# The last block's tokens placed into the expert slots by a matrix product instead of a fetch

## What was changed

- Logits of the last block: its rows minus their mean, not yet scaled, are turned and multiplied by the gate weights; `route` multiplies the logits by the row's scale and adds the gate's bias. ScalarE, not VectorE, copies the turned rows. GpSimd, not VectorE, forms the last block's normalised rows.
- First five tiles (experts 0 and 1): they are fetched once blocks 0 to 14 are scattered, before the last block's scatter. VectorE compares the last block's slot numbers with a table of 1 to 640, which gives a matrix of zeros and ones; a product of the last block's rows with it adds them to the turned tiles in PSUM. `keep_clock(28)` becomes `keep_clock(6)`.
- The other fifteen tiles are fetched after the last scatter as before.
- In the expert loop the next expert's first product comes ahead of the turning of the next five tiles, and ScalarE's `gate_exps` come later.
- The nan rule takes three operations ahead of the select-copy instead of four, so six operations on an output tile instead of seven.

```diff
-            fetch(xe, 0, 3, 0, C, ld_xe[0])
-            fetch(xe, 3, 5, 0, C, ld_xe[1])
-            fetch(xe, 5, 10, 0, C, ld_xe[2])
+            sp.wait_ge(h_used, T)
+            for i in range(2):
+                sp.wait_ge(scattered[i], 16 * (NB // 2 - i))
+            fetch(xe, 0, PLACED, 0, C, ld_xe[0])
+            sp.wait_ge(scattered[1], 16 * NB // 2)
+            fetch(xe, 5, 10, 0, C, ld_xe[1])
             fetch(xr, 0, 10, C, REC, ld_xr[0])
...
+                if i == NB - 1:
+                    pool.wait_ge(xn_ready, NB)
+                    pool.wait_ge(ld_xe[0], 16)
                 nc.gpsimd.indirect_dma_start(xbuf_d, ...
...
-            keep_clock(28, 3)
+
+            def place_slots():
+
+                pe.wait_ge(ld_xe[0], 16)
+                for k in range(PLACED):
+                    nc.tensor.matmul(bank(4 + k // 3, k % 3 * P, (k % 3 + 1) * P), xe[:, k, :], c_("ident"),
+                                     start=(k % 3 == 0), stop=False)
+                keep_clock(6, 3)
+                pe.wait_ge(xn_ready, NB)
+                for i in range(2):
+                    pe.wait_ge(place_ready, i + 1)
+                    n = (3 - i) * P
+                    nc.tensor.matmul(bank(4 + i, 0, n), rec[(NB - 1) % 2][:, 0:C], place[:, 3 * i * P:3 * i * P + n],
+                                     start=False, stop=True).then_inc(xeT_done, 1)
...
             pe.wait_ge(ld_w, 32)
             pe.wait_ge(misc_read, misc_uses(END))
-            turn_slots(0)
+            place_slots()
             first_product(0)
             for e in range(NE):
+                if e + 1 < NE:
+                    first_product(e + 1)
                 if e % 2 == 0 and e + 2 < NE:
                     turn_slots(e // 2 + 1)
-                if e + 1 < NE:
-                    first_product(e + 1)
                 second_product(e)
...
                 link(nc.vector.bn_aggr(mv[:, :], stats[:, :]))
+                if p == NB - 1:
+                    nc.vector.tensor_scalar(pm[:, 0:C], r[:, C:2 * C], mv[:, 0:1], None, ALU.subtract).then_inc(centred, 1)
                 link(nc.vector.tensor_scalar(sv[:, :], mv[:, 1:2], 1e-5, 0.5, ALU.add, ALU.mult))
...
-                if p == NB - 1:
-                    nc.vector.tensor_scalar(r[:, 0:C], r[:, C:2 * C], mv[:, 0:1], sy[:, :], ALU.subtract,
-                                            ALU.mult).then_inc(xn_ready, 1)
...
+                    link(nc.vector.scalar_tensor_tensor(lg, bank(7, NH, NH + NE), sy[:, :], c_("gateb"), ALU.mult, ALU.add))
+                    link(nc.vector.tensor_reduce(mx[:, :], lg, AX, ALU.max))
...
                 dve.sem_inc(slot_ready, 1)
+                if p == NB - 1:
+                    dve.wait_ge(ld_count, 16)
+                    for i in range(2):
+                        a = slice(3 * i * P, 3 * i * P + (3 - i) * P)
+                        nc.vector.tensor_scalar(place[:, a], count[:, a], slot[:, :], None,
+                                                ALU.is_equal).then_inc(place_ready, 1)
                 link(nc.vector.scalar_tensor_tensor(osum[:, :], oha, ohw[:, :], osum[:, :], ALU.is_equal, ALU.add))
                 dve.sem_inc(misc_read, 1)
...
-                    nc.vector.tensor_scalar(high[:, 0:n, :], y, FLT_MAX, 1e4, ALU.is_gt, ALU.mult)
-                    link(nc.vector.tensor_scalar(low[:, 0:n, :], y, -FLT_MAX, -1e4, ALU.is_lt, ALU.mult))
+                    link(nc.vector.tensor_scalar(clip[:, 0:n, :], y, -1e4, 1e4, ALU.max, ALU.min))
                     nc.vector.tensor_scalar(good[:, 0:n, :], y, 0.0, 0.0, ALU.mult, ALU.is_equal)
-                    link(nc.vector.tensor_tensor(fill[:, 0:n, :], high[:, 0:n, :], low[:, 0:n, :], ALU.add))
+                    link(nc.vector.scalar_tensor_tensor(fill[:, 0:n, :], y, 0.0, clip[:, 0:n, :], ALU.min, ALU.max))
                     link(nc.vector.copy_predicated(fill[:, 0:n, :], good[:, 0:n, :], y))
```

More of the change, by code:

```diff
@@ L49 @@
 NOWHERE = 1e6
+PLACED = 5
 HL = L // 2
@@ L53 @@
 BIG = 1e30
-FLT_MAX = float(np.finfo(np.float32).max)
 SCALE = float(HD) ** -0.5
@@ L299, in misc_uses, with program @@
     return n + sum(phase_step(p, k) < t for p in range(NB) for k in (8, 9, 10))
-def program(nc, cst_d, xT_d, x_d, top_d, inner_d, bottom_d, w1_d, w2_d, b2_d, xbuf_d, out_d):
+def program(nc, cst_d, xT_d, x_d, top_d, inner_d, bottom_d, w1_d, w2_d, b2_d, count_d, xbuf_d, out_d):
     with ExitStack() as ctx:
@@ L339, in program @@
         o += TILES * C
-        high, low, fill, good = (front[:, o + i * 3 * C:o + (i + 1) * 3 * C].rearrange("p (n c) -> p n c", n=3)
-                                 for i in range(4))
+        clip, fill, good = (front[:, o + i * 3 * C:o + (i + 1) * 3 * C].rearrange("p (n c) -> p n c", n=3)
+                            for i in range(3))
         good = good.bitcast(U32)
-        assert o + 12 * C <= DEPTH * QPG * L
+        assert o + 9 * C <= DEPTH * QPG * L
         back = sb("back", [P, NH * (KEYS[TOP] + KEYS[INNER]) + 5 * NG * PW])
@@ L361, in program @@
         o += TILES * C
+        count = back[:, o:o + PLACED * P]
+        o += PLACED * P
+        place = back[:, o:o + PLACED * P]
+        o += PLACED * P
         assert o <= size
@@ L438, in program @@
         scattered = [sem(f"scattered{i}") for i in range(2)]
-        ld_xe, ld_xr = [sem(f"ld_xe{i}") for i in range(4)], [sem(f"ld_xr{i}") for i in range(2)]
+        centred, place_ready, ld_count = sem("centred"), sem("place_ready"), sem("ld_count")
+        ld_xe, ld_xr = [sem(f"ld_xe{i}") for i in range(3)], [sem(f"ld_xr{i}") for i in range(2)]
         xeT_done, xeT_ready = sem("xeT_done"), sem("xeT_ready")
@@ L529, in _ @@
                     sp.dma_start(b2w, b2_d.rearrange("p (n c) -> p n c", n=TILES)).then_inc(ld_b2, 16)
+                    sp.dma_start(count, count_d).then_inc(ld_count, 16)
                 store(i)
-            sp.wait_ge(h_used, T)
-            for i in range(2):
-                sp.wait_ge(scattered[i], 16 * NB // 2)
             def fetch(to, lo, hi, c0, c1, done):
@@ L538, in fetch @@
                 sp.dma_start(to[:, lo:hi, :], src).then_inc(done, 16)
-            fetch(xe, 0, 3, 0, C, ld_xe[0])
-            fetch(xe, 3, 5, 0, C, ld_xe[1])
-            fetch(xe, 5, 10, 0, C, ld_xe[2])
+            sp.wait_ge(h_used, T)
[4 more added lines that the diff above has]
+            fetch(xe, 5, 10, 0, C, ld_xe[1])
             fetch(xr, 0, 10, C, REC, ld_xr[0])
-            fetch(xe, 10, TILES, 0, C, ld_xe[3])
+            fetch(xe, 10, TILES, 0, C, ld_xe[2])
             fetch(xr, 10, TILES, C, REC, ld_xr[1])
@@ L652, in _ @@
                 p = query_block(t, 6)
-                if p is not None and p < NB - 1:
+                if p is not None:
                     normed(p)
@@ L1000, in turn_normed @@
             def turn_normed(t, p):
-                pe.wait_ge(xn_ready, p + 1)
+                if p < NB - 1:
+                    pe.wait_ge(xn_ready, p + 1)
+                else:
+                    pe.wait_ge(centred, 1)
                 misc_free(t)
-                nc.tensor.transpose(bank(7, 3 * P, 4 * P), rec[p % 2][:, 0:C], c_("ident")).then_inc(misc_done, 1)
+                nc.tensor.transpose(bank(7, 3 * P, 4 * P), rec[p % 2][:, 0:C] if p < NB - 1 else pm[:, 0:C],
+                                    c_("ident")).then_inc(misc_done, 1)
             def logits(t, p):
@@ L1106, in _ @@
                         turn_main(p, half)
-            keep_clock(28, 3)
+            def place_slots():
[10 more added lines that the diff above has]
+                                     start=False, stop=True).then_inc(xeT_done, 1)
             def turn_slots(q):
-                if q:
-                    pe.wait_ge(ld_xe[2 if q == 1 else 3], 16)
-                    pe.wait_ge(xeT_ready, 2 * q)
+                pe.wait_ge(ld_xe[1 if q == 1 else 2], 16)
+                pe.wait_ge(xeT_ready, 2 * q)
                 for k in range(5):
-                    if q == 0 and k in (0, 3):
-                        pe.wait_ge(ld_xe[k // 3], 16)
                     last = nc.tensor.transpose(bank(4 + k // 3, k % 3 * P, (k % 3 + 1) * P), xe[:, 5 * q + k, :],
@@ L1265, in soften_main, with centred_out @@
                 nc.scalar.activation(pm[:, lo:L], pm[:, lo:L], ACT.Exp, bias=nmin[:, :], scale=-1.0).then_inc(pm_ready, 1)
+            def centred_out(t):
+                act.wait_ge(misc_done, misc_uses(t + 1))
+                nc.scalar.activation(xnT[:, :], bank(7, 3 * P, 4 * P), ACT.Copy).then_inc(misc_read, 1)
             for t in range(END):
@@ L1269, in _ @@
                     hidden_units(t)
+                if query_block(t, 8) == NB - 1:
+                    centred_out(t)
                 if t == 0:
@@ L1305, in _ @@
             rectified(0)
-            gate_exps(0)
             for e in range(NE):
+                if e + 1 < NE:
+                    rectified(e + 1)
                 if e % 2 == 0 and e + 2 < NE:
                     turned_slots(e // 2 + 1)
```

(13 more changed lines are left out.)

## The computation

```python
t = t + _L1_attn_ref(_ln_t(t), ...)
# _L1_ffn_ref(_ln_t(t), ...):
logits = x @ gate_w + gate_b
probs = jax.nn.softmax(logits, axis=-1)
idx = jnp.argmax(probs, axis=-1)
prb = jnp.take_along_axis(probs, idx[:, None], axis=1)[:, 0]
one_hot = jax.nn.one_hot(idx, E, dtype=jnp.float32)
pos = (jnp.cumsum(one_hot, axis=0) * one_hot).sum(-1).astype(jnp.int32) - 1
kept = pos < C
buf = jnp.zeros((E, C, D), dtype=h.dtype).at[idx, pos_safe].set(x, mode='drop')
hmid = jax.nn.relu(jnp.einsum('ecd,edf->ecf', buf, w1) + b1[:, None, :])
ybuf = jnp.einsum('ecf,efd->ecd', hmid, w2) + b2[:, None, :]
y_tok = ybuf[idx, pos_g] * (prb * kept)[:, None]
y = jnp.nan_to_num(y, nan=0.0, posinf=10000.0, neginf=-10000.0)
```

## Where the time went without the edit

| what | value |
| --- | --- |
| time, median of 3 runs | 670.28 us (670.21 to 670.32) |
| time of the profiled execution | 668.23 us |
| span of the profiled execution | 666.4 us |
| TensorE busy | 540.0 us, 81% of the span |
| VectorE busy | 487.6 us, 73% |
| ScalarE busy | 578.6 us, 87% |
| GpSimd busy | 484.2 us, 73% |
| mean granted TensorE clock | 0.964 of full speed |

### Profiler output for the unedited kernel

How to read it: one execution, slowest core, us unless ns; L and a number is a source line. 1 busy time by engine, 2 the same in 40 slices (tenths; PEclk the granted TensorE clock), 3 DMA queues, 4 the chain that set the end, 5 groups by cost and what they waited for, 6 DMA issues and landing times.

```text
span 666.4 us, 12523 instructions
## 1 busy us (share of the span) xinstructions
PE 540.0 (81%) x4580; PEld 270.4 (41%) x4580; DVE 487.6 (73%) x1381; ACT 578.6 (87%) x416; POOL 484.2 (73%) x584
## 2 busy tenths in 40 slices
PE   9999879998989889986877867676686767787992
PEld 6666533343444344443322312222131222357872
DVE  4777667869897977786678987687868768732466
ACT  4777599999999999999999999999999999950540
POOL 1004688978989768969989998888889888710565
PEclk9999998999999889999988999999989999997998
DMA  8700100000000000006200000000000000003300
GB/s 316 238 1 2 64 1 25 40 1 5 10 5 10 5 0 15 10 5 245 100 0 13 14 1 13 10 5 9 4 13 1 13 8 6 11 4 92 85 23 32
DMA packets 14108, 24.32 MB, mean 36 GB/s; under 512 B 1296, under 2 KB 11058, under 8 KB 13024
## 3 DMA queue, kind: packets, MB, share of 16 engines
q1 hardware_dynamic: 12640, 20.63, 9.0%
q0 software_dynamic: 1408, 2.91, 1.3%
HBM read 16.79 MB, written 7.37 MB: 36 GB/s over the span
## 4 chain that ended last, share of the span: by engine, by line
PE 32%; issue 22%; ACT 21%; DVE 18%; POOL 5%; DVEq 0%; POOLq 0%; ACTq 0%
ACT front L1247 18%; PE ps L959 7%; DVE front L1536 3%; PE ps L750 3%; PE ps L1127 3%; POOL front L623 3%; PE ps L1131 3%; PE ps L798 2%; PE ps L779 2%; PE ps L996 2%; PE ps L1019 2%; DVE back L1351 2%; DVE back L1378 1%; PE ps L789 1%; POOL x_one L600 1%
## 5 line engine op out<-in xcount | busy, mean ns | idle before, releaser
L1247 ACT ACTIVATE front<-front 128x4096 f32<-128x4096 f32 (+1 forms) x125 | 418.5, 3394 | 1.3 <-POOL front L623 0.7
L623 POOL TENSOR_SCALAR front<-k,q 128x1024 f32<-128x1024 f32 (+1 forms) x424 | 387.0, 930 | 44.7 <-PE ps L959 36.9
L959 PE MATMUL ps<-front,cst 128*32 128x512 f32 x2032 | 254.2, 621 | 72.6 <-ACT front L1247 65.6
L1536 DVE TENSOR_SCALAR front<-ps,q 128x512 f32<-128x512 f32 x218 | 188.3, 902 | 19.9 <-PE ps L959 16.6
L959 PEld LDWEIGHTS ps<-front,cst 128*32 128x32 f32 x2032 | 55.3, 112 | 188.2 <-issue 97.6
L1173 ACT ACTIVATE back<-back,mn 128x320 f32<-128x320 f32 (+1 forms) x128 | 62.6, 540 | 9.6 <-DVE mn L1351 9.6
L1351 DVE CUSTOM_DVE_ANT_0 back<-ps,back 128x320 f32<-128x320 f32 (+1 forms) x128 | 54.0, 469 | 10.3 <-PE ps L750 8.9
L1568 DVE COPY ptm<-ps 128x512 f32<-128x512 f32 x31 | 21.4, 691 | 37.6 <-PE ps L985 35.9
L1235 ACT ACTIVATE front<-k,q 128x1024 f32<-128x1024 f32 (+1 forms) x50 | 45.9, 950 | 2.0 <-DVE k L1638 2.0
L570 POOL TENSOR_TENSOR lnw<-lny,lnh 128x4 f32<-128x4 f32 (+1 forms) x9 | 1.8, 197 | 57.1 <-DVEq L1511 51.8
L750 PE MATMUL ps<-conv 32*128 32x320 f32 (+1 forms) x256 | 38.4, 472 | 1.6 <-DVE mn L1351 1.3
(11 more groups left out here) (155 smaller groups left out, 695.6 us busy)
## 6 DMA issues: line engine op xcount, KB each, us to landing
back<-in_w SPq DMA_DIRECT2D x2, 2048.0 KB, 11.0
xbuf<-rec SPq DMA_DIRECT2D x1, 2720.0 KB, 21.5
back<-in_top SPq DMA_DIRECT2D x2, 1024.0 KB, 5.9
back<-in_bottom SPq DMA_DIRECT2D x2, 1024.0 KB, 9.1
front<-xbuf SPq DMA_DIRECT2D x2, 720.0 KB, 7.3
back<-in_inner SPq DMA_DIRECT2D x1, 1280.0 KB, 9.8
back<-in_b SPq DMA_DIRECT2D x1, 1280.0 KB, 15.8
xT<-in_xT SPq DMA_DIRECT2D x4, 256.0 KB, 5.4
```

The costliest lines, as they stand in the source:

```text
L623: last = nc.gpsimd.tensor_scalar(ring[u % DEPTH][:, at + lo:at + hi], k4[:, img * L + k0 + lo:img * L + k0 + hi], q4[:, m:m + 1], 1.0, ALU ...
L959: last = nc.tensor.matmul(bank(to)[c * U:(c + 1) * U, :], c_("wa", U - QPG - QPG * row, 2 * U - QPG - QPG * row), ring[t % DEPTH][:, at:at ...
L1247: last = nc.scalar.activation(ring[t % DEPTH][:, 0:to], ring[t % DEPTH][:, 0:to], ACT.Tanh)
L1536: last = nc.vector.tensor_scalar(ring[u % DEPTH][:, at + lo:at + keys], ps[:, base + k0 + lo:base + k0 + keys], q4[:, m:m + 1], None, ALU.add)
```

## Expected

The last block's chain to the first expert was taken as the bound: first expert near 612.4 instead of 616.29 us (3.9 us less), plus 0.3 us for one operation less, sum 4.2 us; forecast 666.2 us, 80% range 663.9 to 668.6.

## On the chip

Run time stayed within half a per cent, down by 0.39%.

| what | before | after |
| --- | --- | --- |
| time, median of 6 runs | 670.33 us (670.21 to 670.47) | 667.37 us (665.92 to 668.56) |
| ratio after to before | | 0.9961, 95% interval 0.9944 to 0.9978 |
| time and span of the profiled execution | 668.23 and 666.4 us | 666.21 and 664.4 us |

What follows compares the result with a forecast made beforehand.

Steps and rivals of the forecast that it cites:

- the experts wait for the last scatter and its fetch: Last block before the change: one chain from normalising through scatter and fetch back, with the experts starting at 616.29 us.
- Logits from centred rows give 0.9 us to the slot numbers: Last block's routing: turn, copy and gate product leave the chain, so the slot stands at about 606.0 instead of 606.90.
- The placing starts near 607.1: After the two comparisons (some 0.7 us), VectorE's last read of the bank, which the placing waits for, comes near 607.1.
- The 22 instructions ahead of the placing product: TensorE's ten turning and twelve clock-keeping instructions, at 7 a us, take 3.2 us, to 610.3.
- The placing product up to 1.4 us, the copy 0.5: Ahead of the first expert: the 384-column product takes up to 1.4 us, ScalarE's copy 0.5; first expert near 612.4.
- Tiles 5 to 9 and the later exponentials cost nothing: Early expert loop: tiles land near 613.5, before two first products finish at 617; exponentials and bias weighing end near 621.
- The end moves with the experts: TensorE is busy without a break from the first expert, so starting 3.9 us earlier moves the end by nearly that.
- One operation less gives 0.3 us at the end: Expert 5's output ahead of the last sends: one operation less gives 0.3 us, the spacing of these operations.
- The strongest way to slower: TensorE's gap between counts and placing keeps 1.2 GHz some 13 us more, costing 6.5 us: 672.6 us; slower chance 0.04.

## Review

### Why the prediction was right in its direction, and its gain 1.1 us too large

The prediction was 666.2 us, 4.1 us less than before; measured were 667.37 us, 2.96 us less, inside its range of 663.9 to 668.6. Its picture of what held the kernel before was wrong, but the sum started from the first expert's own time in the trace, so this didn't enter. The number came near partly by luck: one term was 1.83 us too small, and three others that were off the other way gave 1.05 us of it back.

**The main cause.** The experts start sooner. Counted from the start of the last attention product (from here on "the mark"), the first expert product came after 19.92 us before and comes after 16.81 us now, and the end of the span 2.78 us sooner. What held it before was not the last scatter and the fetch of its tiles, which had landed 2.7 us earlier (near 612.7 us, against a turning that began at 615.39), but 56 idle instructions of TensorE, meant to keep TensorE's clock, which took 9.34 us because two thirds of that time went at 1.2 GHz. With that run cut to 36 and nothing else changed, the first expert came 2.24 us sooner and the kernel took 667.84 us, against 669.40 beside it. The logits from centred rows, with nothing else changed, gave 2.64 us there: 1.43 because the idle run began sooner, and 1.21 because the clock came back 3.4 us sooner and the run was shorter. The placing with the early fetch, the new loop order and the idle run of 12 instructions, but without the centred rows, gave 2.40 us; the placing with the long idle run was not tried. All of it together gave 3.11 us. The parts don't add, because each shortens the same stretch and TensorE's own work at 1.2 GHz is what is left of it. With centred rows and the idle run cut to 36, and no placing, it was 3.66 us, so the placing isn't what brings the gain. (That kernel took 666.22 us, against 670.19 beside it.) The change without its own 12 idle instructions gave 5.14 us and took 665.10 us, against 669.40 beside it: the placing is worth something, and the idle products ahead of it hid that.

**Before the change, the experts wait for the last scatter and its fetch: wrong.** The idle run ended later than the fetch, as said above. TensorE waited for the tiles (1.02 us) only in the kernel with centred rows and the idle run cut to 36.

**Logits from centred rows give 0.9 us to the slot numbers: right, too small.** They gave 1.42 us (10.53 to 9.11 us after the mark). Route (the choice of each token's expert) started 1.23 us sooner and took 0.21 us longer. The rest is the counts (the products from which the slot numbers come), which took 1.00 us before, since the clock fell as they began, and take 0.58 us now, ahead of the fall.

**The placing starts near 607.1: right.** It started at 607.54, in a trace whose mark is 0.78 us later: 10.39 us after the mark, against the 10.73 of the prediction.

**The 22 instructions ahead of the placing product (ten that turn the five tiles, twelve idle ones) take 3.2 us: this is the step that failed.** They took 5.03 us, and the prediction's whole shortfall at the first expert (0.78 us) and more lies here. The 3.2 came from the 7 instructions counted in a window of 1 us. An instruction that lies across the edge of two windows is counted in both: in the kernel before, nine windows from 606 to 615 us count 73, where at most 58 ran (the 56 idle ones and the last two of the counts). By starts, one idle instruction takes 2.56 / 12 = 0.213 us at 1.2 GHz, and a turning one 0.248 us. At full clock 16 idle ones took 1.98 us (from 592.53), 0.124 each, so an instruction costs 1.7 times as much at 1.2 GHz. The 3.2 us are 0.145 each, nearer to the full clock than to the half clock that the prediction itself named. The Trainium skill, "TensorE: Matmul & The Clock Gate", Part 1 (the HAM clock gate), states that back-to-back matmuls of 128 columns start 106.7 ns apart at 1.2 GHz and 55.6 ns at 2.4 GHz. This trace doesn't agree with the sizes for these float32 instructions, 213 and 124 ns, and the measurement decides; it agrees in that the half clock nearly doubles them (1.7 times).

**The placing product up to 1.4 us, the copy 0.5: partly right.** The product took 0.82 us, since the clock came back while it ran; the copy took 0.50. The prediction's own terms, 607.1, 3.2, 1.4 and 0.5, add up to 612.2 and not to its 612.4; the 0.2 us stand in its sum without a name, and the handovers took 0.07. With 0.34 us gained ahead of the placing and 0.13 in handovers, this sums: -0.34 + 1.83 - 0.58 - 0.13 = +0.78 us, the first expert at 16.81 instead of 16.03 us after the mark.

**Tiles 5 to 9 and the later exponentials cost nothing: right for the tiles, partly right for the exponentials.** TensorE turned those tiles at 618.4 straight after two first products, with no idle time. GpSimd's weighing of the bias, which needs the exponentials, ran from 620.66 to 624.48 and didn't end near 621, and VectorE's first weighing at 622.46 waited 2.04 us for it. Counted from the mark it was 1.64 us sooner than before, and not 3.11. The next one, at 626.27, was 2.98 us sooner, so this was made up at once.

**The end moves with the experts: nearly right.** From the first expert to expert 5's weighing it took 32.57 us and before 32.16: 0.41 us given back. In a second trace of the same kernel it took 33.31 us, so 1.15 us was given back there, and the 0.41 is one draw. The timeline of the kernel after shows one place:

```profile
635.51 2.32 PE L1148 MATMUL ps<-front,back 128*128 128x320 f32 x8
...
638.48 1.78 ACT L1323 ACTIVATE front<-ps,cst 128x320 f32<-128x320 f32 x4 [5.24 <-PE ps L1148]
...
640.13 0.78 ACT L1316 ACTIVATE front<-ps 128x384 f32<-128x384 f32 x2
...
640.69 2.42 PE L1148 MATMUL ps<-front,back 128*128 128x320 f32 x8 [0.53 <-ACT front L1316]
```

ScalarE starts expert 5's relu at 638.48, long after TensorE began the products at 635.51. In the new order the copy of the turned tiles stands behind that relu, and TensorE waits 0.53 us for it at 640.69. Before, ScalarE was late at the same place (it took up work again at 640.25, after 4.7 us), but its copy came first there and TensorE had other products to run. In the second trace TensorE waits 0.49 us at this place, so the rest of its 1.15 us came elsewhere. Why ScalarE is late there, stays open; no run tried it.

With 0.27 us less for the operation, 0.17 more for the eight sends and 0.02 behind them this sums: -3.11 + 0.41 - 0.27 + 0.17 + 0.02 = -2.78 us from the mark to the end.

**One operation less gives 0.3 us at the end: right.** It gave 0.27 us. From that weighing to the first send the three traces with six operations took 4.21 to 4.45 us, and the five with seven took 4.54 to 4.72.

**The strongest way to slower, a clock that stays low through the first experts: didn't happen.** The clock came back 15.6 us after the mark, before and after.

Profile against timing: the trace's 2.78 us after the mark agrees with the 2.96 us of the medians and the 2.6 us of the ratio, whose interval (1.5 to 3.8 us) is wide. The second trace of the same kernel gives 2.07 us, which lies in it too.

### What to carry to other kernels

Before data is brought sooner, look whether the engine waits for it at all: here the idle products that were to keep the clock stood between the data and its use, and a change of one number gave 2.24 of the 3.11 us at the first expert (about half of the gain by the timing, whose intervals overlap). Then look at what your own filler holds: taking the twelve idle instructions out of the change gave 2.03 us more. Several edits that shorten one stretch are worth what the longest chain left in it allows, not their sum. And take the length of one instruction from its row at the clock that it will have, by starts, and not from the count of a window.

### What the runs showed of the hardware

- Counted from the start of the last attention product (the mark), the low clock began 8.6 to 9.2 us later in all eight traces. In six it ended 15.6 to 16.0 us after the mark. In the other two, the kernels with centred rows and an idle run straight behind the counts, it ended 12.0 and 12.3 us after the mark. In these two TensorE worked without a pause from 7.8 us after the mark on, so from 0.7 to 1.1 us ahead of the fall. In the change the counts begin at the same 7.8 us, but TensorE then stands still for 1.99 us. A pause alone isn't the difference: in the kernel before there is none behind the counts, but they begin only as the clock falls (8.83 us), and the low clock lasted 6.8 us, all of it filled with work. What decides between 3.4 and 6.8 us stays open; no run varied it alone.
- Idle products did not bring the clock back sooner where TensorE had real work in their place: with the twelve taken out of the change, it still came back 15.6 us after the mark.
- The stretch ahead of the last attention product varied by 2.5 us between traces, almost as much as the whole gain. Times counted from one instruction inside the trace told more than medians of ten runs did, but not everything: two traces of one kernel still differed by 0.20 us at the first expert and by 0.71 at the end.
